# A decoder layer on eight cores: another order of the self-attention work, 13 pieces ahead of the tiles, and key and value pieces paired in the cycles

## The diff under test

The row of biases opens the projection of queries and keys instead of closing it. The self-attention values are made right after the routing product, from weights that now come with the constants (one DMA fewer); the self-attention scores and masks come ahead of nearly all products of the first pieces. The fillers are 5, 2 and 2 in place of 14 and 6. 13 pieces in place of 16 run ahead of the tiles, in another order, and the cycles take two pieces each, a key and a value piece together where there are both. The high parts of chunks 1 and 3 change engines, the low parts are made later, and the sums of magnitudes of the up weights move from ScalarE's work ahead of the tiles into the cycles 0 to 3.

```diff
-BEFORE = 16
-LATE = (2, 1, 1, 2, 2, 1, 1, 2, 2, 2, 2, 2)
-DOWN_MAGNITUDES = (0, 1, 1, 2)
-LOWS = {3: 0, 4: 3, 5: 7}
-SUMS_AT = 3
-TERNARY_AT = (4, 5, 5, 6, 6, 9, 9, 10)
-WARM_FIRST, WARM_LOAD, WARM_OUT, WARM_NORM = 14, 6, 3, 23
+BEFORE = 13
+LATE = (2, 2, 2, 2, 2, 2, 2, 2, 2, 2, 2, 1)
+UP_MAGNITUDES = (0, 1, 2, 3)
+DOWN_MAGNITUDES = (0, 1, 2, 2)
+LOWS = {4: 1, 5: 3}
+SUMS_AT = 4
+TERNARY_AT = (5, 6, 6, 8, 9, 9, 10, 10)
+WARM_FIRST, WARM_TURN, WARM_OUT, WARM_NORM = 5, 2, 3, 23
...
-        VALUES = range(2, PIECES)
-        ORDER = [(n, r) for n in range(CHUNKS) for r in ((*VALUES, 0, 1) if n < 2 else (0, 1, *VALUES))]
+        ORDER = [(0, 2), (0, 3), (0, 4), (0, 5), (0, 0), (0, 1), (1, 2), (1, 3), (1, 0), (1, 1), (2, 0), (1, 4), (1, 5),
+                 (2, 1), (2, 2), (3, 0), (2, 3), (3, 1), (2, 4), (4, 0), (2, 5), (4, 1), (3, 2), (5, 0), (3, 3),
+                 (5, 1), (3, 4), (3, 5), (4, 2), (4, 3), (4, 4), (4, 5), (5, 2), (5, 3), (5, 4), (5, 5)]
...
             def queries_keys():
 
+                te.wait_ge(set_ones, 1)
+                te.wait_ge(brow_in, 16)
+                te.matmul(S[2][:, 0:384], ones[0:1, :], brow[0:1, 0:384], start=True, stop=False)
                 te.wait_ge(first_in, 16)
                 for k in range(KD):
-                    te.matmul(S[2][:, 0:384], xTt[:, k, :], w1[:, k, :], start=k == 0, stop=False)
-                te.wait_ge(set_ones, 1)
-                te.wait_ge(brow_in, 16)
-                te.matmul(S[2][:, 0:384], ones[0:1, :], brow[0:1, 0:384], start=False, stop=True).then_inc(qk_ready, 1)
+                    mm = te.matmul(S[2][:, 0:384], xTt[:, k, :], w1[:, k, :], start=False, stop=k == KD - 1)
+                mm.then_inc(qk_ready, 1)
...
             def turn_queries_keys():
 
+                te.wait_ge(er_ready, 1)
                 te.wait_ge(roped, 1)
...
                 te.wait_ge(kbd_ready, 1)
-                te.wait_ge(er_ready, 1)
+                te.wait_ge(vbd_ready, 2)
...
             queries_keys()
             route()
-            keep_warm(S[0], WARM_LOAD)
+            self_values()
+            keep_warm(A[1], WARM_TURN)
+            turn_queries_keys()
+            keep_warm(A[1], WARM_TURN)
+            self_scores()
             parts(0, 2, (0,))
-            turn_queries_keys()
             parts(2, 4, (0,))
+            masks()
             parts(0, 4, (1,))
-            self_scores()
-            parts(0, 2, (2,))
-            parts(4, 6, (0,))
-            parts(2, 4, (2,))
-            masks()
-            parts(4, 6, (1, 2))
-            parts(6, 8, range(3))
-            self_values()
+            parts(0, 4, (2,))
+            parts(4, 6, range(2))
             turn_exponentials()
-            parts(8, 10, range(2))
+            parts(4, 6, (2,))
             self_products()
             turn_reciprocals()
-            parts(8, 10, (2,))
+            parts(6, 8, range(2))
+            pieces(8, 9)
+            self_project()
+            pieces(9, 10)
+            parts(6, 8, (2,))
             pieces(10, 11)
-            self_project()
-            pieces(11, 14)
             turn_rows()
-            pieces(14, 15)
+            pieces(11, 12)
             cross_queries()
-            pieces(15, BEFORE)
+            pieces(12, BEFORE)
...
# ScalarE, ahead of the tiles
+            for j in range(2):
+                self_values(j)
+            se.wait_ge(qT_ready, 1)
+            se.copy(qT[:, :, :].rearrange("p j n -> p (j n)"), S[0][:, 0:256]).then_inc(qT_copied, 1)
             split_weights(0)
             se.wait_ge(half_in[1], 16)
             se.copy(chi[:, 0, 1, :, :], c0_raw[1]).then_inc(chi0_ready[1], 1)
-            se.wait_ge(qT_ready, 1)
-            se.copy(qT[:, :, :].rearrange("p j n -> p (j n)"), S[0][:, 0:256]).then_inc(qT_copied, 1)
             split_weights(1)
-            split_high(1)
...
# GpSimd
             ge.wait_ge(chi0_ready[1], 1)
+            ge.wait_ge(clo0_ready[0], 1)
             ge.tensor_tensor(clo[:, 0, 1, :, :], c0_raw[1], chi[:, 0, 1, :, :].bitcast(F32), ALU.subtract)\
               .then_inc(clo0_ready[1], 1)
             weights_low(1)
+            split_high(1)
...
# VectorE
             route(0)
-            ve.wait_ge(chi0_ready[0], 1)
-            ve.tensor_tensor(clo[:, 0, 0, :, :], c0_raw[0], chi[:, 0, 0, :, :].bitcast(F32), ALU.subtract)\
-              .then_inc(clo0_ready[0], 1)
             ve.wait_ge(kT_ready, 1)
...
             for part in range(1, 6):
                 route(part)
-            split_low(1)
+            ve.wait_ge(chi0_ready[0], 1)
+            ve.tensor_tensor(clo[:, 0, 0, :, :], c0_raw[0], chi[:, 0, 0, :, :].bitcast(F32), ALU.subtract)\
+              .then_inc(clo0_ready[0], 1)
```

More of the change, by code:

```diff
@@ L53 @@
 HC = CH // 2
-BEFORE = 16
-LATE = (2, 1, 1, 2, 2, 1, 1, 2, 2, 2, 2, 2)
-DOWN_MAGNITUDES = (0, 1, 1, 2)
-FIRST_LATE = 3
-LOWS = {3: 0, 4: 3, 5: 7}
-SUMS_AT = 3
-TERNARY_AT = (4, 5, 5, 6, 6, 9, 9, 10)
+BEFORE = 13
[5 more added lines that the diff above has]
+TERNARY_AT = (5, 6, 6, 8, 9, 9, 10, 10)
 FINISH_AT = (7, 8)
-LATE_ROWS_AT = 3
-GAIN_AT = 8
-WARM_FIRST, WARM_LOAD, WARM_OUT, WARM_NORM = 14, 6, 3, 23
+LATE_ROWS_AT = 4
+GAIN_AT = 7
+WARM_FIRST, WARM_TURN, WARM_OUT, WARM_NORM = 5, 2, 3, 23
 SCALE = float(HD) ** -0.5
@@ L87 @@
 F_QK, F_ALL = KD * 128, KD * 512
+L_K, L_V = KD * 32, KD * 32 + K_ALL
+L_ALL = L_V + KD * 128
 H_ALL = KD * D + KD * HC
@@ L96, in spread, with build @@
     return ap.to_broadcast(shape)
-def build(nc, x, first, consts, values_0, ctx_0b, w_k, w_v1, ctx_in, mask, w_o, w_q2, w_o2, w_up, w_down,
+def build(nc, x, first, consts, values_0, ctx_0b, w_k, ctx_in, mask, w_o, w_q2, w_o2, w_up, w_down,
           rows_early, rows_late, out):
@@ L115, in build @@
         S4 = SC[:, 0:2, :, :].rearrange("p s a n -> p (s a) n")
-        consts_sb = sb("consts_sb", [128, KD * 32 + K_ALL])
-        w1r = consts_sb[:, 0:KD * 32].rearrange("p (k n) -> p k n", k=KD)
-        kc = consts_sb[:, KD * 32:KD * 32 + K_ALL]
+        consts_sb = sb("consts_sb", [128, L_ALL])
+        w1r = consts_sb[:, 0:L_K].rearrange("p (k n) -> p k n", k=KD)
+        kc = consts_sb[:, L_K:L_V]
+        wv1 = consts_sb[:, L_V:L_ALL].rearrange("p (k n) -> p k n", k=KD)
         ident = kc[:, K_ID:K_ID + 128]
@@ L171, in build @@
             wk_raw = early("wk_raw", [128, KD * D])
-            wv1 = early("wv1", [128, KD, 128])
             brow = early("brow", [1, R_BO1])
@@ L240, in build @@
         brow_in = sem("brow_in")
-        wv1_in = sem("wv1_in")
         wk_in = sem("wk_in")
@@ L285, in build @@
         sel_ready = sem("sel_ready")
-        vbd_ready = [sem(f"vbd_ready{j}") for j in range(2)]
+        vbd_ready = sem("vbd_ready")
         qT_ready = sem("qT_ready")
@@ L319, in build @@
         chi0_ready = [sem(f"chi0_ready{h}") for h in range(2)]
-        chi_ready = sem("chi_ready")
-        chi_late_ready = sem("chi_late_ready")
+        chi_ready = [sem(f"chi_ready{n}") for n in range(1, CHUNKS)]
         clo0_ready = [sem(f"clo0_ready{h}") for h in range(2)]
@@ L372, in chunk_in @@
             return c_in[(n - 1) % CR], 16 * ((n - 1) // CR) + 16
-        def high_made(n):
-            return (chi_ready, n) if n < FIRST_LATE else (chi_late_ready, n - FIRST_LATE + 1)
         def raw(n):
@@ L433, in _ @@
             chunk(1)
-            sp.dma_start(wv1[:, :, :], w_v1).then_inc(wv1_in, 16)
             chunk(2)
@@ L468, in route @@
                     for k in range(KD):
-                        mm = te.matmul(S[3][32 * b:32 * b + 32, 0:SLOT], w1r[:, k, :],
+                        mm = te.matmul(S[0][32 * b:32 * b + 32, 0:SLOT], w1r[:, k, :],
                                        xTt[:, k, SLOT * b:SLOT * b + SLOT], start=k == 0, stop=k == KD - 1)
@@ L478, in turn_queries_keys @@
                 mm.then_inc(qT_ready, 1)
-                te.transpose(S[1][:, 0:128], qkr[:, 256:384], ident).then_inc(kT_ready, 1)
+                te.transpose(S[2][:, 0:128], qkr[:, 256:384], ident).then_inc(kT_ready, 1)
             def self_scores():
@@ L513, in self_values @@
             def self_values():
-                te.wait_ge(wv1_in, 16)
-                te.wait_ge(s1_sub, 2)
                 for b in range(B):
@@ L519, in self_values @@
                         for j in range(2):
-                            o = S[3 - j][SLOT * j:SLOT * j + SLOT, 128 * b:128 * b + 128]
+                            o = S[3 - 2 * j][SLOT * j:SLOT * j + SLOT, 128 * b:128 * b + 128]
                             if k < KD:
@@ L529, in turn_exponentials @@
                 te.wait_ge(p1_exp, 2)
+                te.wait_ge(s1_sub, 2)
                 for g in range(NKV):
@@ L536, in self_products @@
             def self_products():
-                for j in range(2):
-                    te.wait_ge(vbd_ready[j], 1)
                 te.wait_ge(pTa_copied, 1)
@@ L605, in product @@
                     else:
-                        te.wait_ge(*high_made(n))
```

(67 more changed lines are left out.)

## The computation

```python
x = _layernorm(x + attn(x))            # 16 query heads, 8 key/value heads of 16, rope,
                                       # keys limited to the top 28 of a sigmoid router per head
x = _layernorm(x + xattn(x, ctx, mask))  # 16 heads of 16 over 1500 context rows, scores clipped to +-50
x = _layernorm(x + ffn(x))             # rmsnorm, 8-bit rows, ternary weights, silu, 256 -> 1024 -> 256
# in xattn:
k, v = ctx @ Wk.T + bk, ctx @ Wv.T + bv
probs = softmax(where(mask, clip(q @ k.T / 4, -50, 50), -50))
```

## Baseline

| what | before |
|---|---|
| time, median of 3 runs | 105.03 us |
| profiled execution: its own time | 104.79 us |
| its span on the slowest core (the cores: 101.6 to 103.0) | 103.0 us |
| TensorE busy | 92.2 us (90%) |
| VectorE busy | 66.1 us (64%) |
| ScalarE busy | 56.5 us (55%) |
| GpSimd busy | 19.3 us (19%) |
| chain that ended last, share of TensorE | 72% |
| scores of the first cycle start at | 36.40 us |
| weighted sums of the last tiles end at | 83.45 us |

### Profiler output for the unedited kernel

How to read it: one execution, slowest core, us unless ns; L and a number is a source line. 1 busy time by engine, 2 the same in 40 slices (tenths; PEclk the granted TensorE clock), 3 DMA queues, 4 the chain that set the end, 5 groups by cost and what they waited for, 6 DMA issues and landing times.

```text
span 103.0 us, 3696 instructions; the slowest of 8 cores (101.6 to 103.0 us)
## 1 busy us (share of the span) xinstructions
PE 92.2 (90%) x1623; PEld 71.1 (69%) x1623; DVE 66.1 (64%) x152; ACT 56.5 (55%) x98; POOL 19.3 (19%) x25
## 2 busy tenths in 40 slices
PE   5999959999999987999999999999799898997900
PEld 2344938869888886687998779998499774434800
DVE  5104997847154209965688799987938554777661
ACT  5003545737387857786876788687556920007400
POOL 7522970020014198000000000000000000260020
PEclk9999999999999999999999999999999999999997
DMA  2789999999971000000000000000000000000001
GB/s 64 211 188 290 303 307 291 356 299 329 272 240 50 0 0 0 6 10 0 6 6 0 6 0 6 6 0 6 0 6 0 6 0 0 0 0 6 0 0 45
DMA packets 3023, 8.54 MB, mean 83 GB/s; under 512 B 463, under 2 KB 1215, under 8 KB 2752
## 3 DMA queue, kind: packets, MB, share of 16 engines
q1 hardware_dynamic: 2936, 8.25, 26.4%
q10 hardware_dynamic: 72, 0.06, 0.2%
HBM read 8.20 MB, written 0.11 MB: 81 GB/s over the span
## 4 chain that ended last, share of the span: by engine, by line
PE 72%; issue 11%; ACT 6%; DVE 5%; POOL 2%; POOLq 1%; DVEq 0%; ACTq 0%
PE SC L619 15%; PE SC L655 13%; PE SC L624 11%; PE A L678 10%; PE SC L702 7%; ACT P L850 3%; PE A L624 3%; PE A L619 3%; POOL small L969 2%; ACT kst L812 1%; PE SC L459 1%; PE SC L522 1%; PE SC L578 1%; PE A L696 1%; PE SC L531 1%
## 5 line engine op out<-in xcount | busy, mean ns | idle before, releaser
L850 ACT ACTIVATE P<-SC,mbias,mscale 125x896 f32<-125x896 f32 (+1 forms) x25 | 25.3, 1066 | 8.6 <-PE SC L655 8.6
L1158 DVE TENSOR_SCALAR P<-P 125x896 f32<-125x896 f32 (+1 forms) x25 | 16.3, 658 | 11.3 <-ACT P L850 11.1
L655 PE MATMUL SC<-qbd,kst 32*125 32x112 f32 x384 | 13.7, 279 | 1.7 <-ACT kst L812 0.8
L655 PEld LDWEIGHTS SC<-qbd,kst 32*125 32x125 f32 x384 | 11.6, 183 | 4.5 <-ACT P L850 1.6
L702 PE MATMUL SC<-warm_w 128*128 128x512 bf16 x46 | 13.2, 447 | 1.1 <-DVE warm_w L1038 1.1
L969 POOL TENSOR_TENSOR small<-small,neg_half 128x1 f32<-128x1 f32 x4 | 2.2, 553 | 55.2 <-DVE small L1219 47.5
L678 PE MATMUL A<-P,v 125*32 125x56 f32 x768 | 12.2, 214 | 0.3 <-ACT v L815 0.3
L678 PEld LDWEIGHTS A<-P,v 125*32 125x32 f32 x768 | 10.4, 110 | 1.6 <-issue 0.4
L702 PEld LDWEIGHTS SC<-warm_w 128*128 128x128 bf16 x46 | 5.0, 112 | 7.8 <-issue 3.3
L812 ACT ACTIVATE kst<-SC,consts_sb 128x500 f32<-128x500 f32 x10 | 6.8, 675 | 3.6 <-PE SC L619 3.5
L624 PE MATMUL SC<-wv_hi,chi 128*125 128x256 f32 x36 | 7.8, 307 | 0.0
(11 more groups left out here) (196 smaller groups left out, 150.0 us busy)
## 6 DMA issues: line engine op xcount, KB each, us to landing
craw<-in_ctx_in SPq DMA_DIRECT2D x5, 500.0 KB, 10.4
up_raw<-in_w_up SPq DMA_DIRECT2D x1, 1024.0 KB, 13.8
down_raw<-in_w_down SPq DMA_DIRECT2D x1, 1024.0 KB, 16.5
rl<-in_rows_late SPq DMA_DIRECT2D x1, 640.0 KB, 12.9
first_sb<-in_first SPq DMA_DIRECT2D x1, 512.0 KB, 3.7
wo<-in_w_o SPq DMA_DIRECT2D x2, 256.0 KB, 11.5
half<-in_values SPq DMA_DIRECT2D x1, 506.0 KB, 7.4
wk_raw<-in_w_k SPq DMA_DIRECT2D x1, 256.0 KB, 8.7
```

Of the source, the lines that this page charges most:

```text
L655: mm = te.matmul(S[rg][0:CT, n:n + PAIR], kst[b][rows_g, r, CT * (i + h):CT * (i + h) + CT], qbd[rows_g, b, r, :, :], start=h == r == 0, s ...
L850: se.activation(o[:, g, :], S4[0:CT, g, n:n + HQ], ACT.Exp, bias=mbias[:, t:t + 1], scale=mscale[:, t:t + 1]).then_inc(p2_exp, 1)
L1158: ve.tensor_scalar(part, part, EXP_MAX, EXP_MIN, ALU.min, ALU.max).then_inc(p2_clip, 1)
```

## Measured

Slower: a run takes 3.2% more time than it did.

The changed kernel takes 108.56 us (median of 4 runs, 108.10 to 108.92) beside 105.10 us for the kernel before on the same chip: a ratio of 1.0325 (95% interval 1.0279 to 1.0372). The forecast was 103.7 us, faster.

What follows compares the result with a forecast made beforehand. The prediction took TensorE to bound the kernel from the first projection to the last weighted sum. It summed 105.0 - 2.8 - 0.5 + 2.0 to about 103.7 us, range 101.9 to 105.5 us.

Steps and rivals of the forecast that it cites:

- About 2 us of new waits, ahead of the scores, the masks and the low context half.: Self-attention before the first pieces: VectorE's rope, routing and selection steps have little TensorE work to hide behind; costs 2 us.
- Fewer fillers: 2.8 us gained.: Start: 5 fillers for 14 let the projection begin 2.3 us sooner; six more becoming four save about 0.5 us.
- Three pieces moved to the cycles are no gain by themselves, and the first cycle gives back about 0.5 us.: Cycles: 3.1 us of pieces returns there; a key and value piece fill the first cycle's 2.10 us wait, worth 0.5 us.
- the way to a slower end: Projection through first pieces: TensorE may stay at 1.2 GHz, some 3 us more, ending at 106.5 us; slower overall 0.20.

## Afterwards

### Why the prediction was wrong

The main cause of the slowdown is a wait that the prediction did not see. TensorE makes the keys and values of the context in "pieces", 13 of them ahead of the tiles, and ScalarE evicts each of them from its bank. On every core TensorE stands idle 2.29 us ahead of the eleventh (piece 10, counted from 0), until ScalarE has evicted piece 6, and on five of the eight cores the granted clock then falls, to a mean of 0.73 over 4 us on one of them. Finishing and evicting pieces 6 and 7 ahead of piece 8 again, and nothing else, brought the ratio to the kernel before from 1.0325 to 1.0042: 3.0 of the 3.4 us.

- **"About 2 us of new waits, ahead of the scores, the masks and the low context half."** The size was near by luck; the place was wrong, and with it the nature. The forecast looked for waits where the self-attention now stands ahead of the first pieces. There only the masks waited, 0.5 to 0.6 us on seven cores; the scores and the low context half did not. The large wait comes from the new order of pieces: the last products of pieces 6 and 7 were moved behind pieces 8 and 9, all pieces raise one counter, and ScalarE's wait for piece 8 is a wait for nine completions. It sat idle for 3.50 us, the last 2.5 of them with piece 8 done, and then two key evictions and a cast of 1.01 us stood in line ahead of the eviction that frees the bank TensorE needed. Reading which semaphore value each eviction waits for, against the new order of completions, would have shown this without a run. Nor had the sum a term for the low clock that can follow such a wait: six products took 2.87 us on one core and 1.65 us on another.

- **Fewer fillers: 2.8 us gained.** Fillers are products of a constant tile; 14 of them held TensorE at the start, and the forecast let the projection of queries and keys begin 2.3 us sooner with 5. In the measured time this term had the wrong sign. The 2.3 us were read on one core: over the eight, the 14 fillers took 4.5 to 5.8 us and the first operands 3.7 to 5.1 us to land, and the projection came to start 1.2 us sooner in the median, at 4.9 instead of 6.1 us. It then ran at the low pace: its four products took 2.9 us instead of 1.29 us, so the routing product behind it began at 7.7 to 9.4 us, against 7.7 to 8.9 us before, 0.5 us sooner in the median and latest on the slowest core. On two cores the value products, too, took 1.05 instead of 0.59 us in both passes, on a third in the first pass, and the slowest core sets the time. With 14 fillers put back the changed kernel went from a ratio of 1.0325 to 1.0192, 1.4 us faster; the kernel before with only 5 fillers became 1.5 us slower. The prediction named this as the way to a slower end, but priced it at 3 us more product time, about twice what these runs show (added to its 103.7 us that makes 106.7, not the 106.5 us it says), and gave it too little weight: the pace of the fillers, 0.41 us first and 0.245 us later, was in the rows. The 14 fillers did delay the work; they also paid for its pace and hid how late the first operands landed on single cores. The Trainium skill, "TensorE: Matmul & The Clock Gate", section "What's actually happening", has 1.2 GHz as the level of an idle engine and 2.4 GHz as the level it is granted when kept busy; the durations of these runs agree, though the granted clock of this trace reads 1.00 in the slow opening as well.

- **Three pieces moved to the cycles are no gain by themselves, and the first cycle gives back about 0.5 us.** The size held, the reason only in part. The cycles (the scores and weighted sums of two tiles each, with the pieces that are left) grew by 2.4 us for 3.1 us of added products, a yield of 0.7 us. The wait for the exponentials in the first cycle, 0.7 us, is gone as forecast, but a new wait of 0.88 us, for VectorE's first clip of the scores, stands in the second cycle. A wait of 0.8 us for a key eviction near the end of the cycles went too, and for that the forecast had no term. The new wait belongs to GpSimd: the clip took 2.98 us while GpSimd wrote 3,072 columns for 2.66 us. With the write moved the clip took 0.63 us, and another VectorE step of 0.41 us took 2.72 us in its place; so it is the overlap with the write that holds VectorE, shown twice. The Trainium skill, "SBUF — State Buffer", section "Who interferes with whom", says that GpSimd and a VectorE instruction in a two-port mode, which `tensor_scalar` can enter, contend for a shared pair of ports, an exclusive lock that whoever issues first keeps for the whole instruction; the trace agrees, the two held steps beginning 0.17 and 0.08 us after the write and ending 0.5 and 0.15 us after it.

With pieces 6 and 7 finished and evicted ahead of piece 8 and the 14 fillers put back, the rest of the change looks even: 104.48 and 104.97 us beside 105.14 us, without an interval; with the write of ones moved as well the ratio was 0.9959 (0.9942 to 0.9976). In the profiled run with both edits seven cores ended at 100.5 to 101.8 us, against 101.6 to 103.0 us for the kernel before; one late core, with a wait of 1.65 us for the clip and the low clock behind it, set the time. The idea of the change, self-attention ahead of the first pieces, was not what cost the time. What stays open: why the clock fell on some cores and not on others behind the same 2.29 us wait, and whether the order on TensorE or that on ScalarE alone would have been enough to remove it.

### What to carry to other kernels

When pieces of work that share one counting semaphore are reordered, check every wait on it: a wait for the n-th completion is a wait for whichever comes n-th, and an engine can sit idle beside finished work. Fillers ahead of late operands are judged by what the first real products then take, on every core, not by the time at which these could begin. Where GpSimd's long writes are moved, look up which VectorE step they will meet next.

### What the runs showed of the hardware

The granted clock in the records reads 1.00 in the first 8 us on every core while a 512-column filler takes 0.41 us and the projection 2.9 us, about double what the same products take at the fast pace; only falls later on, as to means of 0.73 and 0.57 over 4 us, show in that column. Cores with the same program took the faster pace at different times: of the value products after five fillers, five cores ran all or nearly all at 0.59 us for eight, one core half, two cores none. Behind a wait of TensorE of 2.29 us the granted clock fell on five of eight cores, with about 1.2 us of further loss on four of them; behind a wait of 2.1 us in another run it fell on four of eight. A `tensor_scalar` of 0.41 us on VectorE took 2.72 us beside a write of 3,072 columns by GpSimd.
